# Second layer's output projection from split float32r halves, the rest channels' subtraction in VectorE's step 6

### Which function is being tuned?

```python
t = jnp.einsum('bchw,oc->bohw', x, w_in)                 # 384 -> 384 channels
tp = t.reshape(b, hid, hb, P, wb, P)                     # 8 x 8 patches
tf = jnp.fft.rfft2(tp, axes=(3, 5)) * fft_filter[None, :, None, :, None, :]
t = jnp.fft.irfft2(tf, s=(P, P), axes=(3, 5)).reshape(b, hid, h, w)
t = jax.lax.conv_general_dilated(t, w_dw, ..., feature_group_count=hid)   # depthwise 3x3
x1, x2 = (t[:, :hid // 2], t[:, hid // 2:])
g = jax.nn.gelu(x1, approximate=False) * x2              # 192 channels
return jnp.einsum('bchw,oc->bohw', g, w_out)             # 192 -> 384 channels
```

### What was edited?

The output projection's weights are split once into float32r high and low halves. Each chunk's gated product is split too: ScalarE casts the 128 channels (`g_high`) and the rest's 64 (`rest_high`), both in its step 4; GpSimd subtracts the 128 channels' high part after its carry, and VectorE subtracts the rest's high part in its step 6, with high and low parts of the rest stacked on 128 partitions. Two float32 matmuls for each output group become five float32r ones, with the rest's two last. All waits of the first group stand ahead of its first matmul. The output groups and the residual sums move one step later, and ScalarE's 64-channel copy `aside` goes.

```diff
@@ -1107,14 +1107,17 @@
             POOL_CENTRE_AT = 4
             PRODUCT_AT = {4: (0, 1, 1), 5: (1, 3, 1), 6: (3, 4, 1), 7: (4, 5, 1), 0: (5, 6, 2), 1: (6, 7, 2), 2: (7, 8, 2)}
             NORMALISE_AT, HIGH_AT = {0: 0, 2: 1, 3: 2}, {1: 0, 3: 1, 6: 2}
-            GELU_REST_AT, ASIDE_AT, GELU_AT, GATE_AT = 0, 1, 3, 4
+            GELU_REST_AT, GELU_AT, GATE_AT, REST_LOW_AT = 0, 3, 4, 6
             TAPS_AT = {5: (0, 0, 3, 1), 6: (0, 3, 6, 1), 7: (0, 6, 8, 1), 0: (1, 0, 2, 2), 1: (1, 2, 4, 2), 2: (1, 4, 6, 2),
                        3: (1, 6, 8, 2)}
-            OUT_AT = {5: (0, 2), 6: (1, 2), 7: (2, 2), 0: (3, 3), 1: (4, 3), 2: (5, 3)}
-            SUM_AT = {6: (0, 2), 7: (1, 2), 0: (2, 3), 1: (3, 3), 2: (4, 3), 3: (5, 3)}
+            OUT_AT = {6: (0, 2), 7: (1, 2), 0: (2, 3), 1: (3, 3), 2: (4, 3), 3: (5, 3)}
+            SUM_AT = {7: (0, 2), 0: (1, 3), 1: (2, 3), 2: (3, 3), 3: (4, 3), 4: (5, 3)}
 
             wi_high, wi_low = sb("wi_high", [P, T, CH], F32R), sb("wi_low", [P, T, CH], F32R)
-            wo = sb("wo", [P, 2, CH])
+
+
+            wo_raw = sb("wo_raw", [P, 2, CH])
+            wo_high, wo_low = sb("wo_high", [P, 2, CH], F32R), sb("wo_low", [P, 2, CH], F32R)
             taps = sb("taps1", [P, T, 9])
             forward, inverse = sb("forward", [P, P]), sb("inverse", [P, P])
             half_filter = sb("half_filter", [R * (R // 2 + 1), CH])
...
@@ -1129,7 +1132,8 @@
             wi_raw = sb("wi_raw", [P, T, CH])
             y = sb("f_y", [P, 2, 2, CW])
             product = sb("f_product", [P, PRODUCTS, CW])
-            aside = sb("aside", [REST, CW])
+            aside = sb("aside", [P, CW])
+            g_high, g_low, g_rest = (sb(name, [P, CW], F32R) for name in ("g_high", "g_low", "g_rest"))
             s1_ps = [banks[:, i, 0:CH] for i in (0, 1)]
             coef_ps, inv_ps = banks[:, 2, 0:CH], banks[:, 3, 0:CH]
             acc = banks[:, 4:6, :].rearrange("p a n -> p (a n)")
...
@@ -1312,13 +1322,17 @@
                     n = W if tail(c) else HALF
                     from_ = 0 if tail(c) else h * HALF
                     if w == 0:
-                        pe.wait_ge(gated, g + 1)
+                        pe.wait_ge(g_cast, 2 * (g + 1))
+                        pe.wait_ge(g_rest_ready, g + 1)
+                        pe.wait_ge(g_low_ready, g + 1)
                     after(pe, summed, g * OUTS + w - 1)
                     to = out_ps[w % 2][:, 0:n]
-                    nc.tensor.matmul(to, wo[:, 0, m * P:(m + 1) * P], y[:, s, 0, from_:from_ + n], start=True, stop=False)
-
-                    nc.tensor.matmul(to, wo[:, 1, m * P:(m + 1) * P], y[:, s, 1, from_:from_ + n],
-                                     start=False, stop=True).then_inc(out_ready, 1)
+                    terms = [(wo_high, 0, g_high), (wo_low, 0, g_high), (wo_high, 0, g_low), (wo_high, 1, g_rest),
+                             (wo_low, 1, g_rest)]
+                    for i, (weights, k, moving) in enumerate(terms):
+                        last = nc.tensor.matmul(to, weights[:, k, m * P:(m + 1) * P], moving[:, from_:from_ + n],
+                                                start=(i == 0), stop=(i == len(terms) - 1))
+                    last.then_inc(out_ready, 1)
 
                 def slot(b, k, odd):
                     for j in range(NBLK):
...
@@ -1402,6 +1416,18 @@
 
                     after(act, pooled, (b * NC + c) * CHAIN + i - PRODUCTS + 1)
                     tap_product(product[:, i % PRODUCTS], c, s, POOLED, DVE_TAPS[i]).then_inc(products, 1)
+
+                def gated_high(b, c, s):
+                    n = height(c) * W
+
+                    after(act, out_ready, (b * NC + c) * OUTS)
+                    act.wait_ge(freed, b * NC + c + 1)
+                    nc.scalar.copy(g_high[:, 0:n], y[:, s, 0, 0:n]).then_inc(g_cast, 1)
+
+                def rest_high(b, c, s):
+                    n = height(c) * W
+                    act.wait_ge(gated, b * NC + c + 1)
+                    nc.scalar.copy(g_rest[REST:, 0:n], y[REST:, s, 1, 0:n]).then_inc(g_cast, 1)
 
                 def slot(b, k, odd):
                     for j in range(NBLK):
...
@@ -1411,8 +1437,12 @@
                             i, back = CENTRE_AT[j]
                             if chunk_at(b, k, back):
                                 centre(*chunk_at(b, k, back), place(b, odd, back), i)
+                        if j == GATE_AT and chunk_at(b, k, 2):
+                            gated_high(*chunk_at(b, k, 2), place(b, odd, 2))
                         if j == POOL_CENTRE_AT and chunk_at(b, k, 1):
                             pool_centre(*chunk_at(b, k, 1), place(b, odd, 1))
+                        if j == GATE_AT and chunk_at(b, k, 2):
+                            rest_high(*chunk_at(b, k, 2), place(b, odd, 2))
                         if transformed(b, k, j - INV_LAG):
                             write_window(b, k, place(b, odd, 0 if j >= INV_LAG else 1), j - INV_LAG)
                         if j in PRODUCT_AT:
...
@@ -1425,11 +1455,10 @@
                             g, s, n = two[0] * NC + two[1], place(b, odd, 2), height(two[1]) * W
                             if j == GELU_REST_AT:
                                 act.wait_ge(tapped, (2 * g + 1) * CHAIN)
-                                nc.scalar.activation(y[0:REST, s, 1, 0:n], y[0:REST, s, 1, 0:n], ACT.Gelu
+                                after(act, gated, g)
+
+                                nc.scalar.activation(aside[REST:, 0:n], y[0:REST, s, 1, 0:n], ACT.Gelu
                                                      ).then_inc(rest_done, 1)
-                            if j == ASIDE_AT:
-                                after(act, gated, g)
-                                nc.scalar.copy(aside[:, 0:n], y[REST:2 * REST, s, 1, 0:n]).then_inc(rest_done, 1)
                             if j == GELU_AT:
                                 act.wait_ge(pooled, (g + 1) * CHAIN)
                                 nc.scalar.activation(y[:, s, 0, 0:n], y[:, s, 0, 0:n], ACT.Gelu).then_inc(gelu_done, 1)
...
@@ -1481,6 +1508,13 @@
                 for t in range(T):
                     split_low(0, 0, 0, t)
 
+                def gated_low(b, c, s):
+                    g, n = b * NC + c, height(c) * W
+                    after(pool, out_ready, g * OUTS)
+                    pool.wait_ge(g_cast, 2 * g + 1)
+                    nc.gpsimd.tensor_tensor(g_low[:, 0:n], y[:, s, 0, 0:n], g_high[:, 0:n].bitcast(F32),
+                                            ALU.subtract).then_inc(g_low_ready, 1)
+
                 def slot(b, k, odd):
                     one, two = chunk_at(b, k, 1), chunk_at(b, k, 2)
                     new = following(b, k) if transformed(b, k) else None
...
@@ -1491,6 +1525,8 @@
                             split_low(*new, 1 - odd, i - 6)
                     if chunk_at(b, k, 0):
                         carry(b, k, place(b, odd, 0))
+                    if two:
+                        gated_low(*two, place(b, odd, 2))
                     for i in range(5):
                         if one:
                             add(*one, place(b, odd, 1), i)
...
@@ -1500,11 +1536,14 @@
 
             @block.vector
             def _(dve):
-                dve.wait_ge(f_weights, 16 * 8)
+                dve.wait_ge(f_weights, 16 * 9)
                 dve.wait_ge(filter_ready, 2)
                 nc.vector.tensor_copy(wi_high[:], wi_raw[:]).then_inc(wi_split, 1)
                 dve.wait_ge(wi_split, 1)
                 nc.vector.tensor_tensor(wi_low[:], wi_raw[:], wi_high[:].bitcast(F32), ALU.subtract).then_inc(wi_split, 1)
+                nc.vector.tensor_copy(wo_high[:], wo_raw[:]).then_inc(wo_split, 1)
+                dve.wait_ge(wo_split, 1)
+                nc.vector.tensor_tensor(wo_low[:], wo_raw[:], wo_high[:].bitcast(F32), ALU.subtract).then_inc(wo_split, 1)
 
                 def filter_block(b, k, j):
                     p = (b * C + k) * NBLK + j
...
@@ -1530,11 +1569,18 @@
                     dve.wait_ge(tapped, (2 * g + 2) * CHAIN)
                     dve.wait_ge(gelu_done, g + 1)
                     nc.vector.tensor_tensor(y[:, s, 0, 0:n], acc[:, 0:n], y[:, s, 0, 0:n], ALU.mult).then_inc(freed, 1)
-                    dve.wait_ge(rest_done, 2 * g + 2)
+                    dve.wait_ge(rest_done, g + 1)
 
                     dve.wait_ge(freed, g + 1)
-                    nc.vector.tensor_tensor(y[0:REST, s, 1, 0:n], y[0:REST, s, 1, 0:n], aside[:, 0:n],
+                    nc.vector.tensor_tensor(y[REST:, s, 1, 0:n], y[REST:, s, 1, 0:n], aside[REST:, 0:n],
                                             ALU.mult).then_inc(gated, 1)
+
+                def rest_low(b, c, s):
+                    g, n = b * NC + c, height(c) * W
+                    dve.wait_ge(g_cast, 2 * g + 2)
+                    after(dve, out_ready, g * OUTS)
+                    nc.vector.tensor_tensor(g_rest[0:REST, 0:n], y[REST:, s, 1, 0:n], g_rest[REST:, 0:n].bitcast(F32),
```

(25 more changed lines are left out.)

### Where does the old version spend its time?

How to read it: one execution, slowest core, us unless ns; L and a number is a source line. 1 busy time by engine, 2 the same in 40 slices (tenths; PEclk the granted TensorE clock), 3 DMA queues, 4 the chain that set the end, 5 groups by cost and what they waited for, 6 DMA issues and landing times. The chain is left out here.

```text
span 4120.8 us, 58266 instructions
## 1 busy us (share of the span) xinstructions
PE 3477.8 (84%) x18270; PEld 2784.9 (68%) x18270; DVE 3434.0 (83%) x3518; ACT 2706.3 (66%) x3890; POOL 2955.6 (72%) x1312
## 2 busy tenths in 40 slices
PE   0199999999969999999997189895899998999997
PEld 0188787788758778788785067774776675766664
DVE  7699999999978999999998456665488888688888
ACT  0088988988867988898987100000678777777775
POOL 0288998989977988998987045453577777677775
PEclk9999999999979999999998589997899999999998
DMA  8412122122111122122111188885233333333332
GB/s 355 183 68 77 59 75 75 60 71 78 62 52 61 66 70 77 60 74 77 59 59 46 52 299 314 330 313 220 91 126 133 134 126 125 109 122 135 137 123 96
DMA packets 202221, 499.72 MB, mean 121 GB/s; under 512 B 18612, under 2 KB 97348, under 8 KB 195780
## 3 DMA queue, kind: packets, MB, share of 16 engines
q1 hardware_dynamic: 189252, 447.49, 29.8%
q10 hardware_dynamic: 12800, 50.33, 3.1%
HBM read 307.16 MB, written 152.87 MB: 112 GB/s over the span
## 5 line engine op out<-in xcount | busy, mean ns | idle before, releaser
L761 DVE SCALAR_TENSOR_TENSOR banks<-u,taps,banks 128x1024 f32<-128x1024 f32 (+2 forms) x1428 | 1694.1, 1223 | 72.8 <-ACT banks L564 52.6
L695 POOL TENSOR_TENSOR pool_y<-pool_y,product 128x1024 f32<-128x1024 f32 (+1 forms) x544 | 1281.5, 2356 | 193.9 <-ACT product L564 112.7
L450 PE MATMUL banks<-x_high,wq_high 128*128 128x512 f32 x1728 | 729.2, 422 | 29.8 <-POOL x_low L678 29.8
L1465 POOL TENSOR_TENSOR f_y<-f_y,f_product 128x1024 f32<-128x1024 f32 (+1 forms) x272 | 617.7, 2271 | 188.4 <-ACT f_product L1384 161.7
L564 ACT ACTIVATE product<-u,taps 128x1024 f32<-128x1024 f32 (+1 forms) x680 | 747.5, 1127 | 5.4 <-POOL pool_y L695 3.9
L450 PE MATMUL banks<-x_high,wq_low 128*128 128x512 f32 x1728 | 686.5, 397 | 0.0
L450 PE MATMUL banks<-x_low,wq_high 128*128 128x512 f32 x1728 | 685.7, 397 | 0.0
L1524 DVE SCALAR_TENSOR_TENSOR banks<-f_u,taps,banks 128x1024 f32<-128x1024 f32 (+1 forms) x510 | 626.5, 1228 | 8.9 <-ACT banks L1384 1.2
L552 ACT COPY u<-banks 128x512 f32<-128x512 f32 x576 | 348.8, 606 | 186.7 <-PE banks L450 186.7
L1045 POOL TENSOR_TENSOR v_low<-vs,v_high 128x1024 fp32r<-128x1024 f32 x96 | 228.0, 2403 | 334.7 <-DVE v_high L1060 334.7
L450 PEld LDWEIGHTS banks<-x_high,wq_high 128*128 128x128 f32 x1728 | 329.7, 191 | 87.8 <-issue 29.9
(11 more groups left out here) (128 smaller groups left out, 6930.6 us busy)
## 6 DMA issues: line engine op xcount, KB each, us to landing
st_x<-in_x SPq DMA_DIRECT2D x16, 3072.0 KB, 10.0
a_x<-in_x SPq DMA_DIRECT2D x32, 1536.0 KB, 7.0
vs<-v_scratch SPq DMA_DIRECT2D x32, 1536.0 KB, 12.2
p_x<-in_x SPq DMA_DIRECT2D x32, 1536.0 KB, 8.5
x_scratch<-p_x ACTq DMA_DIRECT2D x32, 1536.0 KB, 10.2
f_xw<-x_scratch SPq DMA_DIRECT2D x32, 1536.0 KB, 6.6
f_xr<-x_scratch SPq DMA_DIRECT2D x30, 1536.0 KB, 6.7
out<-f_xr SPq DMA_DIRECT2D x30, 1536.0 KB, 5.6
```

Of the source, the lines that this page charges most:

```text
L450: last = nc.tensor.matmul(up[h], w[:, k, t * P:(t + 1) * P], xp[:, s, k, h * HALF:(h + 1) * HALF], start=(k == 0 and i == 0), stop=(k == T ...
L695: nc.gpsimd.tensor_tensor(to, to, product[:, ADDED.index((e, i)) % PRODUCTS, 0:r1 * W], ALU.add).then_inc(pooled, 1)
L761: nc.vector.scalar_tensor_tensor(image(to, r0, r1), shifted(t, tap, r0, r1), taps[:, t, tap:tap + 1], image(acc[d % 2], r0, r1), ALU.mult, ...
L1465: nc.gpsimd.tensor_tensor(to, to, product[:, i % PRODUCTS, 0:height(c) * W], ALU.add).then_inc(pooled, 1)
```

### How fast was the old version?

| what | value |
|---|---|
| time, median of 3 | 4116.1 us (4114.63 to 4116.62) |
| profiled execution | 4122.65 us, span 4120.8 us |
| busy share of the span | PE 84%, DVE 83%, ACT 66%, POOL 72% |
| busy in 3200 to 3400 us (second layer, 200 us) | PE 191.27, DVE 163.87, ACT 155.96, POOL 147.63; granted clock 1.00 |
| second gate product (L1536), two starts | 3399.32 and 3435.61 us: 36.29 us from slot to slot |
| ACT copy of 64x1024 (L1432), mean | 1047 ns |
| ACT cast of 128x1024 to float32r (L1354), mean | 1040 ns |
| DVE product of 64x1024 (L1536), mean | 1218 ns |
| POOL subtraction of 128x1024 (L1453), mean | 2496 ns |
| PE waits for ACT f_u (at L1305), 3000 to 3800 us | 22.7 us in 40 |
| DVE waits for PE L1305 (at L1513), 3000 to 3800 us | 124.3 us in 67 |

### What happened to the run time?

Change in run time: +3.5%.

The changed kernel took 4262.17 us (median of 4, 4260.64 to 4265.24) against 4116.36 us before, a ratio of 1.0354 with a 95% interval of 1.0336 to 1.0372: slower by 146 us. Up to 2700 us the two traces agree: TensorE's busy time there is 2211.71 us before and 2207.32 us after. The loss lies in the second layer.

The account below looks back on a forecast made before the run. The prediction took a second-layer ring of waits from gate to gate, with TensorE nearly packed, as the bound: 14.2, 20.4 and 2.1 us make 36.7 against 36.29 us, +13 us, taken as +6: 4122 us, range 4075 to 4150.

Parts of the forecast that it names:

- nothing would be won from TensorE's shorter matmuls: Whole kernel: 4122 us predicted, +6 us; faster by over 0.2% 0.35, within 0.2% 0.24, slower by over 0.2% 0.41.
- the saving in six output groups: TensorE, second layer: six groups save 3.3 us a slot, about 105 us over 32 slots, if TensorE alone decided.
- a ring of waits: Second layer: one slot's gate product leads through ScalarE, VectorE and the output groups to the next one's, in 36.29 us.
- The pitch of a group: TensorE's output groups: five float32r matmuls take 1.17 us against 1.72 us for two float32, so 0.55 us less each.
- The sum of the ring: One second-layer slot: 14.2, 20.4 and 2.1 us make 36.7 us against 36.29, +0.4 us a slot, +13 us in all.
- The first distance: Gate to first output group: 5.7 + 2.0 + 0.7 + 5.2 + 1.2 = 14.8 us, less up to 0.6 us, 14.2.
- the 0.6 us taken off for overlap: Gate to first output group: up to 0.6 us subtracted from the chained 14.8 us, giving 14.2 us.
- The second: First to last output group on TensorE: five pitches lose 0.55 us each and roughly 1 us of stalls, 20.4 us.
- Two of the ring's links: Second-layer slot: gate product leads through ScalarE; VectorE's four taps and the subtraction come before the first output group.
- The subtraction's size: VectorE's added rest subtraction, before the first output group: 1.2 us, taken from the like product.
- The casts: ScalarE's step 4: about 2.1 us of casts ahead of the copy TensorE already waited 0.92 us for; 2.0 us chained.

### Why was the prediction wrong?

**The main cause.** The changed kernel took 4262.2 us against 4116.4 because the change lengthened, at two places, the way through which the engines wait for one another once a slot: by a subtraction of 64 x 1024 elements that takes 2.1 us and stands in VectorE's program order ahead of everything that TensorE needs next, and by two casts on ScalarE (1.04 us each) ahead of a window copy that TensorE and then VectorE wait for. With the subtraction's own wait taken from TensorE the time stayed at 4261.3 us; with the subtraction left out as well it was 4158.7 us; with the casts also behind the window copy it was 4124.5 us, against 4120.1 us for the kernel before, measured beside it. So 137 of the 146 us are these two, with the clock that they cost. Everything else that the change did (the casts themselves, GpSimd's subtraction, the later step, less what TensorE's shorter groups give) is in that last kernel and comes to some 5 us.

**That nothing would be won from TensorE's shorter matmuls: right.** The forecast was 4122 us, about no change, since the saving in six output groups would be spent on a ring of waits. The pitch of a group fell as said: where TensorE has no wait, two groups stand 4.06 us apart (3311.72 and 3315.78 us), and before it was 4.61 us (3423.32 and 3427.93 us), 0.55 us more. But the time went 146 us up where 6 were forecast, and lies 112 us above the range.

**The sum of the ring: this is the step that failed.** The forecast added the slot up from three distances: from the gate product through ScalarE, VectorE's four taps and the subtraction to the first output group; from there along TensorE's six groups; and back to the gate. The trace gives all three (starts, us):

| kernel | gate to first group | first to last group | last group to gate | slot |
|---|---|---|---|---|
| before | 5.70 | 24.24 | 6.35 | 36.29 |
| forecast | 14.2 | 20.4 | 2.1 | 36.7 |
| changed | 16.77 | 22.14 | 2.05 | 40.96 |
| changed, TensorE's wait for the subtraction removed | 12.07 | 26.84 | 2.05 | 40.96 |
| changed, subtraction one step earlier | 13.53 | 22.05 | 2.15 | 37.73 |
| changed, casts behind the window copy | 14.16 | 22.30 | 2.06 | 38.52 |

The first distance was 2.6 us too small: the casts lengthened the way from the gate to the filter product of step 5 by 2.8 us (5.97 to 8.72) and not 2.0, the subtraction took 2.1 us and not 1.2, the 0.6 us taken off for overlap did not come, and small gaps make the rest. The second was 1.7 us too small, nearly all of it in the first pitch, 5.63 us for 4.06, where TensorE's clock was low; the forecast had no term for the clock. Together that is 4.3 us a slot, 136 us over 32 slots.

**Two of the ring's links: wrong too.** The gate product does not start ScalarE's cast: the product ended at 3331.50 us and the cast began at 3333.44 us, behind other work of ScalarE, which had no wait since step 3. And the subtraction does not hold the slot through the first output group alone. With the rest's two matmuls reading another tile, so that TensorE did not wait for the subtraction, the first group came 4.7 us sooner after the gate, but the slot stayed as it was. TensorE then waited 3.50 us one step later, for a filter product that VectorE does behind the same subtraction, and its granted clock was 0.52 in the 6 us behind that pause, against 0.72 in the 6 us behind the pause of the changed kernel; that the two effects cancel so closely is chance. What counts is the subtraction itself: left out, it gave 103 us. Moved into VectorE's wait of step 5, with nothing else changed, it let the kernel take 4180.5 us, 22 us more than with the subtraction left out.

**The subtraction's size: mis-sized.** The forecast took 1.2 us from the gate product on the same 64 x 1024 elements; it took 2.09 us in both subtractions of the slot shown. GpSimd's timeline of the changed kernel bears on the difference:

```profile
3343.41 2.36 POOL L1492 TENSOR_TENSOR f_y<-f_y,f_product 128x1024 f32<-128x1024 f32 x1
3345.72 3.37 POOL L1480 TENSOR_TENSOR f_low<-f_xw,f_high 128x1024 fp32r<-128x1024 f32 x1
```

VectorE's subtraction starts at 3344.76 us, while GpSimd's addition runs until 3345.77 us, and ends at 3346.85 us, 1.08 us after it; GpSimd's next subtraction then takes 3.37 us where the mean before was 2.50. By these rows the two took turns. With VectorE's subtraction left out, GpSimd's took 2.36 us at the same place. The Trainium skill, in "SBUF — State Buffer", section "SBUF: two separate sides", says that VectorE and GpSimd share a pair of ports as an exclusive lock for a whole instruction, and that a VectorE instruction with both inputs in SBUF takes part; by these rows the trace agrees, about 1 us on either side. VectorE's taps, which read one operand from PSUM, keep their 1.28 us beside GpSimd. No run moved GpSimd's work away from VectorE's subtraction, so for its 2.09 us the lock is argued and not shown.

**The casts: right in kind, too small.** The forecast put 2.0 us on the way from the gate to the filter product of step 5, and it was 2.8 us. VectorE's wait there grew by 2.6 us (2.96 to 5.58): the pause of TensorE grew from 0.92 to 2.51 us, and the transform behind it ran at half clock, 1.62 us for 0.91. With the casts behind the window copy alone the wait was 2.72 us and the kernel took 4199.6 us, 63 us less; with the subtraction already left out the same move gave 34 us.

**The clock: not in the forecast.** TensorE paused 4.61 us ahead of a chunk's first output group, and its granted clock was 0.52 in the 3 us behind (0.50 behind the pause of 2.51 us, 1.00 in the 22 us from 3311 us on). The first two groups stood 5.63 us apart instead of 4.06. With 18 extra matmuls in that pause the distance was 4.05 us and the kernel took 4231.2 us, so 31 of the 146 us are, net, the price of the clock behind that pause. It is not a third cause: with the subtraction left out the pause is gone too. The Trainium skill, in "TensorE: Matmul & The Clock Gate", section "What's actually happening", describes two states of the array's clock, 1.2 and 2.4 GHz; the trace agrees, with a matmul pitch of 0.43 and 0.23 us for 512 columns.

**The account of a slot.** From 36.29 to 40.97 us, +4.68 us, by VectorE's timelines: the subtraction +2.1; the wait of step 5 +2.6; the waits of step 0 +1.1 (1.68 to 2.75); the two short waits ahead of the gate that went away, 0.74 + 0.92, -1.7. That makes +4.1; the remaining 0.6 us are gaps of 0.1 to 0.2 us between instructions. Thirty-two slots give 150 us, against 146 measured.

**What stays open.** With both costs away the slot shown is 36.2 us (3305.07 to 3341.24 us), as before, although each of six TensorE groups is 0.55 us shorter; VectorE waits 2.90 and 2.43 us for TensorE in it, and TensorE 1.74 us for GpSimd's low half in step 0. Which of these holds the gain back was not tried.

### What carries over to other kernels?

When several in-order engines feed one another, write down for one period the work and the waits of each engine, and place an added instruction into a wait of the engine that gets it, not merely ahead of its reader: the same 2.1 us subtraction cost 82 us more one step later. Removing one wait tells only whether that wait alone binds: here the longest one on TensorE, 4.6 us in each slot, was worth nothing, as the next wait behind it ended at the same producer and brought its own slow stretch. Of an added cast ask what stands behind it on its engine and who waits for that.

### What did the runs show of the hardware that was not expected?

A VectorE subtraction with both operands in SBUF took 2.09 us beside a running GpSimd addition, and the like product 1.22 us; in the run with the 18 extra matmuls one took 2.87 us, at another phase of GpSimd's work. TensorE's clock fell to half behind a pause of only 2.51 us (granted clock 0.50, a six-matmul transform at 1.62 us for 0.91). It did not do so behind every such pause: in the run with the subtraction one step earlier the transform took 0.91 us behind 2.81 us of waiting, and 1.62 us behind 2.80 us one slot before. In the kernel with both costs away the clock stayed at 1.00 from 3303 to 3340 us, with a pause of 1.74 us in it.
